# Loads of x in two transfers of two channel tiles, with a wait of VectorE for each half

## The diff under test

Every load from the second image on becomes two transfers, of channel tiles 0 and 1 and of tiles 2 and 3, with a semaphore for each. VectorE waits for the first half ahead of the moments of tiles 0 and 1, and for the second half ahead of those of tiles 2 and 3. ScalarE waits for both. The loads of the first image stay whole.

```diff
-        x_loaded = [sem(f"x_loaded{k}") for k in range(GROUPS)]
+        x_loaded = [[sem(f"x_loaded{k}_{p}") for k in range(GROUPS)] for p in range(2)]
...
-                sp.dma_start(x_ring[:, :, bass.ds((m % RING) * CHUNK, CHUNK)],
-                             x_chunks[m // GROUPS, :, :, bass.ds(m % GROUPS * CHUNK, CHUNK)])\
-                    .then_inc(x_loaded[(j + AHEAD) % GROUPS], 16)
+                for p in range(2):
+                    t0, t1 = 2 * p, 2 * p + 2
+                    sp.dma_start(x_ring[:, t0:t1, bass.ds((m % RING) * CHUNK, CHUNK)],
+                                 x_chunks[m // GROUPS, :, t0:t1, bass.ds(m % GROUPS * CHUNK, CHUNK)])\
+                        .then_inc(x_loaded[p][(j + AHEAD) % GROUPS], 16)
...
-                        act.wait_ge(x_loaded[j + ROUND_LEAD - GROUPS], loads_of(n + 1))
+                        for p in range(2):
+                            act.wait_ge(x_loaded[p][j + ROUND_LEAD - GROUPS], loads_of(n + 1))
...
-                    dve.wait_ge(x_loaded[k], loads_of(image_ahead))
+                    dve.wait_ge(x_loaded[0][k], loads_of(image_ahead))
                     dve.sem_inc(dve_paced, 1)
-                    channel_stats(stats_at, k, (0,))
+                    channel_stats(stats_at, k, (0, 1))
+                    dve.wait_ge(x_loaded[1][k], loads_of(image_ahead))
+                    dve.sem_inc(dve_paced, 1)
                 if norms and j == NORM_FROM:
                     norm_weights(n + 1)
                 elif stats_on and k == GROUPS - 1:
 
-                    channel_stats(stats_at, k, (1, 2, 3)).then_inc(stats_done, 1)
+                    channel_stats(stats_at, k, (2, 3)).then_inc(stats_done, 1)
                     norm_channels(image_ahead)
                 elif stats_on:
-                    channel_stats(stats_at, k, (1, 2))
+                    channel_stats(stats_at, k, (2,))
                 add_y(g, 0, at, before)
                 if stats_on and k != GROUPS - 1:
-                    channel_stats(stats_at, k, (1, 2, 3) if norms and j == NORM_FROM else (3,))
+                    channel_stats(stats_at, k, (2, 3) if norms and j == NORM_FROM else (3,))
                 add_y(g, 1, at, before)
```

More of the change, by code:

```diff
@@ L268, in load @@
                 at = (GROUPS * n + j) * CHUNK
-                sp.dma_start(x_ring[:, :, at:at + CHUNK],
-                             x_chunks[n, :, :, j * CHUNK:(j + 1) * CHUNK]).then_inc(signal, 16)
-            load(0, 0, first_loaded[0])
+                parts = [(0, CT)] if len(signal) == 1 else [(0, 2), (2, CT)]
+                for (t0, t1), done in zip(parts, signal):
+                    sp.dma_start(x_ring[:, t0:t1, at:at + CHUNK],
+                                 x_chunks[n, :, t0:t1, j * CHUNK:(j + 1) * CHUNK]).then_inc(done, 16)
+            load(0, 0, [first_loaded[0]])
             sp.dma_start(wconv_raw[:, :], w_conv).then_inc(params_loaded, 16)
@@ L283, in _ @@
             for k in range(1, GROUPS):
-                load(0, k, first_loaded[k])
+                load(0, k, [first_loaded[k]])
             for k in range(GROUPS, AHEAD):
-                load(1, k - GROUPS, x_loaded[k - GROUPS])
+                load(1, k - GROUPS, [x_loaded[0][k - GROUPS], x_loaded[1][k - GROUPS]])
             def transpose(g, j, first=False):
@@ L760, in _ @@
             for k in range(STATS_LEAD - GROUPS):
-                dve.wait_ge(x_loaded[k], loads_of(1))
+                for p in range(2):
+                    dve.wait_ge(x_loaded[p][k], loads_of(1))
                 channel_stats(HW + k * CHUNK, k)
```

## What the kernel has to compute

```python
def _gn(v, G=32, eps=1e-5):                 # moments over 16 channels x 56 x 56
    g = v.reshape(B_, G, C_ // G, H_, W_)
    ...
    return ((g - m) / jnp.sqrt(s + eps)).reshape(v.shape)

def conv(x, ...):                           # x is _gn(x) here
    f = relu(einsum('nchw,oc->nohw', x, W_conv) + b_conv[None, :, None, None])   # 512 -> 128
    g = relu(x.mean((2, 3)) @ W_conv.T + b_conv)
    kern1 = ((g[:, :, None] * wk + bk) * wck + bck).reshape(N, CM, 5, 5)
    kern2 = ((g[:, :, None] * wk2 + bk2) * wck2 + bck2).reshape(N, CM, 3, 3)
    o1 = depthwise(f, kern1, dil=1, pad=2)
    o2 = depthwise(f, kern2, dil=2, pad=2)
    y1 = einsum('nchw,oc->nohw', o1, W_fuse) + b_fuse[None, :, None, None]       # 128 -> 256
    y2 = einsum('nchw,oc->nohw', o2, W_fuse) + b_fuse[None, :, None, None]
    return concatenate([y1, y2], axis=1)

x = x + conv(_gn(x), ...)
```

## Where the time went without the edit

| | |
|---|---|
| measured, median of 3 | 1777.41 us |
| profiled execution, its own time | 1781.02 us |
| its span | 1779.2 us |
| TensorE (PE) busy | 1700.1 us, 96% |
| VectorE (DVE) busy | 1363.2 us, 77% |
| ScalarE (ACT) busy | 1264.4 us, 71% |
| GpSimd (POOL) busy | 1428.8 us, 80% |
| DMA moved | 514.49 MB, 289 GB/s on average |
| load of a chunk (896 KB), issue to landing | 6.4 us |
| store of a chunk (896 KB) | 5.0 us |
| transpose of fp to ft | 4.1 us |

### Profiler output for the unedited kernel

How to read it: one execution, slowest core, us unless ns; L and a number is a source line. 1 busy time by engine, 2 the same in 40 slices (tenths; PEclk the granted TensorE clock), 3 DMA queues, 4 the chain that set the end, 5 groups by cost and what they waited for, 6 DMA issues and landing times.

```text
span 1779.2 us, 56627 instructions
## 1 busy us (share of the span) xinstructions
PE 1700.1 (96%) x19630; PEld 1560.9 (88%) x19630; DVE 1363.2 (77%) x2392; ACT 1264.4 (71%) x2179; POOL 1428.8 (80%) x1325
## 2 busy tenths in 40 slices
PE   1899999999999999999999999999999999999997
PEld 1789999999999989999989999999998889999986
DVE  7678787778787777787787787787787777787754
ACT  1677777777777777777777777777777777777774
POOL 5778888888888888888888887888887888888883
PEclk9999999999999999999999999999999999999999
DMA  7599999999999999999999999999999999999966
GB/s 277 119 283 301 294 300 312 301 294 297 296 301 314 295 299 296 298 299 316 295 300 295 296 296 316 296 298 294 298 298 310 288 299 297 298 308 302 296 197 198
DMA packets 646003, 514.49 MB, mean 289 GB/s; under 512 B 416224, under 2 KB 645856, under 8 KB 645984
## 3 DMA queue, kind: packets, MB, share of 16 engines
q1 hardware_dynamic: 645984, 514.25, 98.7%
HBM read 205.92 MB, written 205.52 MB: 231 GB/s over the span
## 4 chain that ended last, share of the span: by engine, by line
DMA 40%; POOL 21%; ACT 10%; issue 9%; DVE 9%; SPq 5%; PE 4%; POOLq 1%; DVEq 1%; ACTq 0%
DMA ft<-fp 28%; POOL fp L381 16%; DMA x_ring<-in_x_dram 11%; ACT fp L507 7%; POOL x_lo L374 4%; DVE stats L591 4%; DVE x_ring L719 3%; ACT x_hi L486 3%; SPq L296 2%; SPq L304 2%; DVE chan L660 1%; PE y_banks L782 1%; PE f_bank L782 1%; PE y_banks L783 0%; PE y_banks L784 0%
## 5 line engine op out<-in xcount | busy, mean ns | idle before, releaser
L374 POOL TENSOR_TENSOR x_lo<-x_ring,x_hi 128x448 fp32r<-128x448 f32 x896 | 928.9, 1069 | 102.5 <-ACT x_hi L486 101.5
L591 DVE BATCH_NORM_STATS2 stats<-x_ring 128x6 f32 (+1 forms) x896 | 509.8, 615 | 285.6 <-DMA x_ring<-in_x_dram 284.5
L381 POOL TENSOR_TENSOR fp<-f_pair,fp 128x896 f16<-128x896 f32 x224 | 425.6, 1900 | 173.3 <-ACT fp L507 173.2
L719 DVE SCALAR_TENSOR_TENSOR x_ring<-y_banks,bfuse,x_ring 128x896 f32 (+3 forms) x512 | 513.2, 1018 | 52.4 <-PE y_banks L784 51.4
L486 ACT ACTIVATE x_hi<-x_ring 128x448 fp32r (+1 forms) x896 | 444.5, 568 | 0.0
L837 PE MATMUL even_bank<-band_hi,ft 128*128 128x96 f16 (+3 forms) x3136 | 389.5, 202 | 6.7 <-DMA ft<-fp 6.7
L838 PE MATMUL even_bank<-band_lo,ft 128*128 128x96 f16 (+3 forms) x3136 | 388.6, 202 | 0.0
L839 PE MATMUL even_bank<-band_hi,ft 128*128 128x96 f16 (+3 forms) x3136 | 387.5, 201 | 0.0
L507 ACT ACTIVATE fp<-f_pair 128x896 f16<-128x896 f32 x224 | 212.5, 948 | 210.4 <-DMA ft<-fp 210.4
L782 PE MATMUL f_bank<-x_hi,wn_hi 128*128 128x448 f32 (+1 forms) x896 | 349.7, 390 | 5.7 <-POOL wn_lo L400 4.4
L837 PEld LDWEIGHTS even_bank<-band_hi,ft 128*128 128x128 f16 x3136 | 298.6, 98 | 54.0 <-issue 46.6
(11 more groups left out here) (107 smaller groups left out, 2535.5 us busy)
## 6 DMA issues: line engine op xcount, KB each, us to landing
x_ring<-in_x_dram SPq DMA_DIRECT2D x224, 896.0 KB, 6.4
out_dram<-x_ring SPq DMA_DIRECT2D x224, 896.0 KB, 5.0
ft<-fp SPq DMA_TRANSPOSE x224, 4.1
wconv_raw<-in_L_conv_W_conv_dram SPq DMA_DIRECT2D x1, 256.0 KB
wfuse_raw<-in_L_conv_W_fuse_dram SPq DMA_DIRECT2D x1, 128.0 KB
bfuse<-in_L_conv_b_fuse_dram SPq DMA_DIRECT2D x2, 0.5 KB
taps_row<-in_L_conv_wck_dram SPq DMA_DIRECT2D x2, 0.0 KB
taps_row<-in_L_conv_bck_dram SPq DMA_DIRECT2D x2, 0.0 KB
```

The source lines that it names most:

```text
L374: pool.tensor_tensor(x_lo[:, s, t, 0:CHUNK], x_ring[:, t, bass.ds(at, CHUNK)], x_hi[:, s, t, 0:CHUNK].bitcast(F32), ALU.subtract).then_inc ...
L381: pool.tensor_tensor(fp[:, 1, :], f_all, fp[:, 0, :], ALU.subtract).then_inc(fl_ready, 1)
L591: ins = nc.vector.bn_stats(stats[:, t, bass.ds(BN * k, BN)], x_ring[:, t, bass.ds(at, CHUNK)])
L719: ins = nc.vector.scalar_tensor_tensor(xs, y_halves[:, h, :, lo:hi], bfuse[:, h:h + 1], xs, ALU.add, ALU.add)
```

## Measured

The kernel now needs 0.54% more time.

The kernel with the split loads took 1786.95 us (median of 4 runs, 1784.78 to 1788.5) against 1777.14 us for the kernel before (median of 4 runs): a ratio of 1.0054, with a 95% interval of 1.0037 to 1.0072. It is slower by 9.8 us, where a gain of 18 us was forecast.

What follows compares the result with a forecast made beforehand. The prediction took TensorE to bound the kernel, waiting only for the channel moments. 31 images times 0.6 to 0.73 us gave 19 to 23 us, cut to 18 us for longer transposes: 1759 us, range 1751 to 1774 us.

Steps and rivals of the forecast that it cites:

- The step that only the channel moments keep TensorE waiting: TensorE's wait for the moments, 0.73 us an image: taking two of four moments in VectorE's idle time removes most of it.
- The step that the first half lands 2 us or more ahead of the second: Load of an image's last chunk: first half lands 2 us or more ahead; some 1.1 us suffices for two moments.
- The step that the second half lands when the whole did: Load of an image's last chunk: second half at most a few tenths later, leaving 0.7 to 1.1 us an image.
- The step that the loop of the transposes is a second limit close by: Loop of transpose, rounding, subtraction, 7.46 us without slack: transposes sharing DMA engines lengthen a little, giving back part of the gain.
- The strongest way to a slower end: Split loads lengthen each of 224 transposes by 0.15 us, adding 34 us against 22 us gained: about 1789 us; slower 0.10.

## Looking back

### Why the prediction was wrong

**The main cause.** Making every load two transfers lengthens the DMA transposes of f that run beside it, from 4.09 to 4.28 us on average, and these stand in a loop without slack (transpose, rounding on ScalarE, subtraction on GpSimd, next transpose). An image has seven turns of it; six are plain, and the seventh holds the end of the norm of the next image. The six grew from 43.87 to 44.98 us an image. That is 1.11 x 31 = 34 us, and the seventh gave back only 0.79 x 31 = 24 us. Two runs show it. With the loads split and nothing gained from it (VectorE waiting for both halves at the old place) the kernel took 1818.7 us, 41 us more than before. With only the last chunk of each image split, so that one load in seven pays and the moments on the path still gain, it took 1759.53 us, 18 us less than before.

**The step that only the channel moments keep TensorE waiting, 0.73 us an image, and that taking two of the four in VectorE's idle time removes most of it: right as a mechanism.** With the last chunk alone split, that wait fell from 18.9 to 0.8 us between 200 and 1600 us, and the time fell by 17.8 us, near the forecast of 18 us. Going from split loads with the old waits to the waits by halves brought the aggregation forward by 1.03 us, near the forecast of 1.1 us.

**The step that the first half lands 2 us or more ahead of the second, as half the bytes go first: mis-sized.** The first half landed 8.96 us behind the transpose and the second 10.15 us, 1.2 us apart (means of 170 steps). That was still enough for two moments of 0.55 us each.

**The step that the second half lands when the whole did, at most a few tenths later: the term that was too small.** It landed 10.15 - 9.57 = 0.58 us later. Counted over one turn of the loop, the aggregation started 12.10 - 11.58 = 0.52 us earlier and not 0.7 to 1.1. That turn had itself grown by 0.3 us; counted from the transpose just ahead, the aggregation started 4.85 - 4.04 = 0.81 us earlier, which is what the seventh interval gained. I gave the issue on the sync engine as the reason for a delay. That alone isn't it: whole loads issued 1.0 us later than before landed only 0.07 us later (9.64 against 9.57 us). Why two transfers end later than one stays open.

The Trainium skill, "DMA: Bandwidth & Descriptors", section "Rules for kernel authors", says of two transfers to disjoint partition halves that they serialize on the same engines and that one transfer should be used. Here the halves are channel tiles and both span all partitions, but for the last byte the traces agree: no time was gained on it, and 0.58 us were lost. The first half still landed 0.6 us ahead of the whole (8.96 against 9.57 us), and where a wait on the path hung on it, in one load of seven, the split paid.

**The step that the loop of the transposes is a second limit close by, and takes back a part: this step failed.** I saw the loop, said that it had no slack, and then took 18 us in place of a sum of 19 to 23 us, a charge of a few microseconds without a number behind it. The loop took 34 us. The chain that ended last already had 28% of its time in the transpose and 16% in the subtraction of the same loop, and between 200 and 1600 us TensorE's idle time was only 19.4 of 1400 us, 1.4%. With the last chunk alone split TensorE waits only 1.6 us in that window and an image takes 52.98 us, so its own work is about 52.9 us, against 53.58 us of the kernel before: two cycles of nearly the same length ran side by side. After the change TensorE waits 9.1 us for the transposed f in that window, against 0.5 us.

**How the second transfer lengthens the transposes.** The last byte of a load lands behind the issue of the next transpose, 2.27 us before and 2.60 us after on average over the plain turns, and the later it lands, the longer that transpose (a correlation of 0.97 in the kernel after). Turns with equal landing have equal transposes, with whole loads as with split ones: 4.15 us in both where the last byte landed 2.4 to 2.5 us behind the issue, 4.23 and 4.25 us at 2.5 to 2.6. Which of the two holds up the other these turns don't show.

**The strongest way to a slower end, named in the prediction, is what came about.** It put 0.15 us on each of the 224 transposes, 34 us in all, against a gain of 22 us, and gave 1789 us. Measured were 0.19 us on average, which count in six turns of seven, 34 us, a gain of 24 us and 1786.95 us. It got a chance of one in ten.

**What the prediction didn't mention.** In step 4 of an image the norm weights (the convolution's weights scaled by the new norm) now wait behind two moments and the second half. Put back as before, that alone gave 1783.41 us in place of 1786.95, about 3.5 us. With whole loads the same order cost nothing (1776.88 against 1777.36 us), so this cost needs the split loads. Whether it comes from the second wait or from the late second half was not tried.

### What to carry to other kernels

Split a transfer only where its first half ends a wait on the path; here that was one load in seven, worth 1%, while splitting all of them cost 0.5%. Before counting on idle time in front of a wait, ask what else uses the DMA engines at that moment, and put the price of a small delay on every loop without slack that runs through them: 0.19 us on a transpose, six times an image, was more than the whole gain. Where an engine's idle time is almost nothing and the chain that ended last runs through another loop, treat the two as equal limits.

### What the hardware showed that was not expected

- A load issued later needn't land later. Issued 0.48 us later the whole load landed at 9.47 us behind the transpose, against 9.57 us in the kernel before and 9.49 us in the kernel with whole loads and the new order, which takes the same time, so 0.1 us is within the spread; the store ahead of it took 4.6 instead of 5.0 us, and the kernel was faster by 0.26% (1774.73 us, against 1780.2 us of the kernel before measured beside it). Issued 1.02 us later it landed at 9.64 us, and the kernel was slower by 0.41%. Why the first gained was not tried.
- With two transfers of the same bytes the packets took longer: those of 1792 bytes 87.0 ns each on average in place of 85.7, and there are 16 more packets of 4 bytes a step, 80 in place of 64.
- While the transpose's packets of 256 bytes start, some 1.2 to 3.4 us behind its issue, hardly any of 1792 bytes do. In the kernel before, these fall from 16 in the 0.2 us at 1.4 us to 0.1 at 2.0 us; in the kernel after from 25 to 2.5, so the load's tail reaches further into the transpose (means over the plain turns).
- The sync engine's transpose instruction lasts longer behind a split load: on average 1.95 us in place of 1.45 us over 170 steps, which also puts the store's issue from 2.01 to 2.51 us behind the start of the transpose. This longer issue isn't what makes the transposes land late: where the load's last byte landed 2.4 to 2.5 us behind the issue, the instruction lasted 1.53 us with whole loads and 1.80 us with split ones, and the transpose took 4.15 us in both. Whether the later store makes the load land later stays open.
